# Probabilities transposed in paired halves of 64 rows, and both score pairs in one group

**Profile.** The page is one execution under the profiler, slowest core; times in us unless marked ns, Lnnn a source line. Parts: engine busy times, 40 slices in busy tenths (PEclk is TensorE's granted clock), DMA queues, the critical chain, the costliest instruction groups (busy, mean ns, idle before and its releaser), DMA issues.

```text
span 3873.2 us, 121911 instructions
## 1 busy us (share of the span) xinstructions
PE 3760.9 (97%) x29700; PEld 3103.0 (80%) x29700; DVE 3497.5 (90%) x15831; ACT 3306.3 (85%) x9345; POOL 2829.3 (73%) x4324
## 2 busy tenths in 40 slices
PE   6889999999999999999999999999999999999997
PEld 3368888888888888888888888888888888888886
DVE  9969999999999999999999999999999999999997
ACT  7988888888888888888888888888888888888885
POOL 7957777777777777777777777777777777777775
PEclk9999999999999999999999999999999999999998
DMA  6510000000000000000000000000000000000000
GB/s 194 175 32 19 18 19 19 19 19 18 19 18 19 19 19 19 18 19 18 19 19 19 19 18 19 18 19 19 19 19 18 19 18 19 19 19 19 18 19 12
DMA packets 111719, 104.84 MB, mean 27 GB/s; under 512 B 10544, under 2 KB 110912, under 8 KB 111552
## 3 DMA queue, kind: packets, MB, share of 16 engines
q1 hardware_dynamic: 111680, 104.40, 8.6%
HBM read 69.75 MB, written 34.60 MB: 27 GB/s over the span
## 4 chain that ended last, share of the span: by engine, by line
PE 89%; ACT 6%; issue 3%; DVE 1%; POOL 0%; DMA 0%; ACTq 0%; SPq 0%; DVEq 0%; POOLq 0%
PE bank L456 41%; PE bank L415 17%; PE bank L507 12%; PE bank L552 6%; PE bank L483 6%; PE bank L560 4%; ACT pT L684 4%; PE bank L436 1%; ACT xg L651 1%; ACT xt L658 0%; DVE bn L811 0%; ACTq L275 0%; DMA xg<-in_x_dram 0%; ACT tt_hi L734 0%; POOL ln L1043 0%
## 5 line engine op out<-in xcount | busy, mean ns | idle before, releaser
L670 ACT ACTIVATE prob<-prob,neg_max 128x256 f32<-128x256 f32 x2048 | 1019.8, 503 | 4.7 <-DVE neg_max L861 4.7
L861 DVE CUSTOM_DVE_ANT_0 prob<-bank,neg_bias 128x256 f32<-128x256 f32 x2048 | 797.0, 417 | 49.2 <-issue 46.1
L882 DVE TENSOR_TENSOR Y<-bank,wt 128x384 f32<-128x384 f32 (+1 forms) x1536 | 751.4, 506 | 24.4 <-PE bank L456 2.1
L684 ACT COPY pT<-bank 128x512 f32<-128x512 f32 x1024 | 596.5, 583 | 122.6 <-PE bank L415 122.6
L1087 POOL TENSOR_TENSOR Y<-Y 128x512 f32<-128x512 f32 x512 | 665.1, 1299 | 7.2 <-DVE Y L882 7.2
L677 ACT ACTIVATE prob<-prob,rsum 128x256 f32<-128x256 f32 x1536 | 666.4, 501 | 0.6 <-DVE rsum L869 0.6
L1101 POOL TENSOR_TENSOR rstd<-ve,neg_half 128x2 f32<-128x2 f32 x256 | 182.4, 712 | 606.6 <-DVE ve L938 606.6
L456 PE MATMUL bank<-we_hi,tt_hi 128*128 128x384 f32 (+1 forms) x1536 | 535.6, 349 | 31.9 <-DVE tt_lo L960 3.2
L415 PE MATMUL bank<-ident,prob 128*128 128x128 f32 x4096 | 545.8, 276 | 3.3 <-DVE prob L874 1.3
L507 PE MATMUL bank<-pT,v_s 128*64 128x256 f32 x4096 | 499.8, 386 | 0.0
L456 PE MATMUL bank<-we_hi,tt_lo 128*128 128x384 f32 (+1 forms) x1536 | 494.1, 322 | 0.0
(11 more groups left out here) (120 smaller groups left out, 10734.3 us busy)
## 6 DMA issues: line engine op xcount, KB each, us to landing
xg<-in_x_dram SPq DMA_DIRECT2D x32, 1024.0 KB, 5.7
xin<-in_x_dram SPq DMA_DIRECT2D x256, 128.0 KB, 2.0
out_dram<-outb SPq DMA_DIRECT2D x256, 128.0 KB, 1.7
pair_bias<-pb SPq DMA_DIRECT2D x128, 8.0 KB
neg_bias<-pair_bias SPq DMA_DIRECT2D x1, 896.0 KB, 5.4
stage_e<-in_L_ffn_expert_w_dram SPq DMA_DIRECT2D x1, 512.0 KB, 6.6
mask_q<-in_L_conv_mask_dram SPq DMA_DIRECT2D x1, 256.0 KB, 3.3
stage_w<-in_L_conv_Wq_dram SPq DMA_DIRECT2D x1, 128.0 KB, 8.3
```

The lines of the kernel that those rows point to most:

```text
L670: nc.scalar.activation(prob[:, h, a], prob[:, h, a], ACT.Exp, scale=-1.0, bias=neg_max[:, h, a:a + 1], accum_out=sums[:, h, a:a + 1])\
L684: nc.scalar.copy(pT[:, h], PT_BANK[h][:]).then_inc(pT_s[h], 1)
L861: V.tensor_tensor_reduce(prob[:, h, a], SC_BANK[h][:, a * L:(a + 1) * L], neg_bias[:, h, a], 1.0, 0.0, ALU.add, ALU.min, neg_max[:, h, a:a ...
L882: V.tensor_tensor(Y[:, buf, t, first * D:(first + num) * D].rearrange("p (e c) -> p e c", e=num), bank[:, 0:num * D].rearrange("p (e c) -> ...
```

**Timings so far.**

- time, median of three: 3876.93 us
- time of the profiled execution: 3875.02 us
- its span: 3873.2 us
- TensorE busy (matmul): 3760.9 us, 97%
- TensorE busy (weight load): 3103.0 us, 80%
- VectorE busy: 3497.5 us, 90%
- ScalarE busy: 3306.3 us, 85%
- GpSimd busy: 2829.3 us, 73%
- chain that ended last: PE 89%, ACT 6%, issue 3%, DVE 1%
- granted TensorE clock: 0.996

**Reference program.**

```python
# x: (256 rows, 256 positions, 128 channels), 4 heads of 64, 8 experts, 2 chosen
h = layernorm(layernorm(x)) * gamma + beta
q, k, v = h @ Wq * 64**-0.5, h @ Wk, h @ Wv          # per row: 256 x 4 heads x 64
s = k_q . q_v  + mask_bias[q, v] + pair_bias[row, v, head]
attention = softmax(s over v)                        # per row and head: 256 x 256
o = (attention @ v) * sigmoid(h @ Wu + bu)
x = x + (o @ Wo + bo) * mask
t = layernorm(x)
x = x + sum of the 2 best experts of t, weighted     # all 8 experts are computed
```

**Modification.** Each transpose of a 128 x 128 piece becomes two transposes of 64 rows x 128 columns, one on each half of the partitions, with the matching 64 x 64 part of the identity as the moving operand. The two halves go to two neighbouring PSUM banks; heads 0 and 2 share one pair of banks, heads 1 and 3 the other. ScalarE still makes one copy per head, which now reads 256 columns from each of two banks and puts runs of 64 columns in place, and it waits for both heads of the bank pair to be transposed. The scores of pair 0 move behind the second group of transposes, next to those of pair 1. To suit this, banks are dealt out anew, `probs_transposed` waits in an instruction of its own, ScalarE and VectorE do the sums and the normalisation of heads 3 and 1 earlier, ScalarE's copies of heads 2 and 0 come before `xt_f`, and VectorE makes `tt_lo` before any logits.

```diff
-        SC_BANK = (B[6], B[0], B[7], B[4])
-        PT_BANK = (B[3], B[1], B[6], B[2])
+        psum = ctx.enter_context(nc.psum_tensor("bank", [P, 8, 512], F32))
+        B = [psum[:, k] for k in range(8)]
+
+        SC_BANK = (B[4], B[0], B[7], B[6])
+        PT_BANKS = (psum[:, 3:5], psum[:, 1:3])
...
                 def probs_transposed(h, n):
-                    till(pe, prob_s[h], n)
-                    for a in range(T):
-                        for t in range(T):
-                            mm = transpose(PT_BANK[h][:, t * L + a * P:t * L + (a + 1) * P],
-                                           prob[:, h, a, t * P:(t + 1) * P])
+
+                    till_alone(pe, prob_s[h], n)
+                    for t in range(T):
+                        for a in range(T):
+                            col = ((h // 2 * T + t) * T + a) * HALF
+                            for k in range(2):
+                                part = slice(k * HALF, (k + 1) * HALF)
+                                mm = nc.tensor.transpose(PT_BANKS[h % 2][:, k, col:col + HALF],
+                                                         prob[part, h, a, t * P:(t + 1) * P], ident[part, part])
                     mm.then_inc(pt_ready[h], 1)
...
-                    turn(1, (pT_s[2], n[2]), (yc_s[1], n[3] - 1), (lgt_s[0], n[1] - 1), (lgt_s[1], n[1] - 1))
-                    turn(1, (qlo_s, n[1]), (lgt_s[2], n[1] - 1), (lgt_s[3], n[1] - 1))
-                    scores(0, n[1])
                 if on[2]:
...
                     probs_transposed(3, n[2])
...
                     probs_transposed(1, n[2])
                 if on[3]:
...
                         mm = transpose(TT_BANK[:, t * P:(t + 1) * P], tn[:, t])
                     mm.then_inc(tt_ready, 1)
                 if on[1]:
+                    turn(2, (pT_s[0], n[2]), (pT_s[2], n[2]), (yc_s[1], n[3] - 1), (lgt_s[0], n[1] - 1),
+                            (lgt_s[1], n[1] - 1))
+                    turn(1, (qlo_s, n[1]), (lgt_s[2], n[1] - 1), (lgt_s[3], n[1] - 1))
+                    scores(0, n[1])
...
                     scores(1, n[1])
...
                 def probs_out(h, n):
                     till(act, pt_ready[h], n)
+                    till(act, pt_ready[(h + 2) % H], n)
                     till(act, pv_ready[h // 2], n - 1)
-                    nc.scalar.copy(pT[:, h], PT_BANK[h][:]).then_inc(pT_s[h], 1)
+                    cols = slice(h // 2 * L, (h // 2 + 1) * L)
+                    nc.scalar.copy(pT[:, h].rearrange("p (x k j) -> p k x j", k=2, j=HALF),
+                                   PT_BANKS[h % 2][:, :, cols].rearrange("p k (x j) -> p k x j", j=HALF))\
+                        .then_inc(pT_s[h], 1)
```

More of the change, by code:

```diff
@@ L40, in metaformer_kernel @@
     T = L // P
+    HALF = P // 2
     BLK = HC // P
@@ L68, in metaformer_kernel @@
         bias_rows = nc.dram_tensor("pair_bias", (ROWS // 2, H, T * L), F32, kind="Internal").ap()
-        B = [ctx.enter_context(nc.psum_tensor(f"bank{k}", [P, 512], F32)) for k in range(8)]
-        SC_BANK = (B[6], B[0], B[7], B[4])
-        PT_BANK = (B[3], B[1], B[6], B[2])
+        psum = ctx.enter_context(nc.psum_tensor("bank", [P, 8, 512], F32))
+        B = [psum[:, k] for k in range(8)]
+        SC_BANK = (B[4], B[0], B[7], B[6])
+        PT_BANKS = (psum[:, 3:5], psum[:, 1:3])
         XT_BANK = B[5]
@@ L84, in metaformer_kernel @@
         WB_BANK = B[7]
-        EC_BANK = (B[1], B[6])
+        EC_BANK = (B[1], B[4])
         EA_BANK = (B[7], B[2])
-        EB_BANK = (B[1], B[4])
+        EB_BANK = (B[1], B[6])
         ident = sb("ident", [P, P])
@@ L540, in step2 @@
                     experts(EB_BANK[1], 1, EXC, EXC * D, eb_ready[1], n[4])
-                    turn(1, (gated_s, n[2] - 1), (ttlo_s, n[3] - 1), (pT_s[0], n[2] - 1), (thu_s, n[1] - 1),
-                            (wT_s, n[4] - 1))
+                    turn(1, (gated_s, n[2] - 1), (ttlo_s, n[3] - 1), (pT_s[0], n[2] - 1), (pT_s[2], n[2] - 1),
+                            (thu_s, n[1] - 1), (wT_s, n[4] - 1))
                     till(pe, wt_s, n[4])
@@ L563, in step2 @@
                     turn(1, (wT_s, n[4]), (gated_s, n[2] - 1), (ttlo_s, n[3] - 1), (pT_s[0], n[2] - 1),
-                            (thu_s, n[1] - 1))
+                            (pT_s[2], n[2] - 1), (thu_s, n[1] - 1))
                     project_rows(U_BANK, wu, range(BLK), u_ready, n[1])
                 if on[4]:
-                    turn(1, (klo_s, n[0] - 1), (pT_s[3], n[2] - 1), (ya_s[1], n[4] - 1))
+                    turn(1, (klo_s, n[0] - 1), (pT_s[1], n[2] - 1), (pT_s[3], n[2] - 1), (ya_s[1], n[4] - 1))
                     experts(EA_BANK[1], 1, 0, EXC * D, ea_ready[1], n[4])
@@ L580, in step2 @@
                 if on[2]:
-                    turn(1, (yc_s[1], n[3] - 1), (lgt_s[0], n[1] - 1), (lgt_s[1], n[1] - 1), (pT_s[2], n[2] - 1))
+                    turn(1, (yc_s[1], n[3] - 1), (lgt_s[0], n[1] - 1), (lgt_s[1], n[1] - 1),
+                            (pT_s[0], n[2] - 1), (pT_s[2], n[2] - 1))
+                    turn(1, (thu_s, n[1]), (wT_s, n[4]), (gated_s, n[2] - 1), (ttlo_s, n[3] - 1),
+                            (pT_s[0], n[2] - 1), (pT_s[2], n[2] - 1))
                     probs_transposed(2, n[2])
-                    turn(1, (thu_s, n[1]), (wT_s, n[4]), (gated_s, n[2] - 1), (ttlo_s, n[3] - 1),
-                            (pT_s[0], n[2] - 1))
                     probs_transposed(0, n[2])
                 if on[4]:
-                    turn(1, (yc_s[0], n[3] - 1), (pT_s[1], n[2] - 1), (yb_s[0], n[4] - 1))
+                    turn(1, (yc_s[0], n[3] - 1), (pT_s[1], n[2] - 1), (pT_s[3], n[2] - 1), (yb_s[0], n[4] - 1))
                     experts(EB_BANK[0], 0, EXC, EXC * D, eb_ready[0], n[4])
@@ L599, in step2 @@
                     mm.then_inc(v_ready, 1)
-                    turn(1, (pT_s[2], n[2]), (yc_s[1], n[3] - 1), (lgt_s[0], n[1] - 1), (lgt_s[1], n[1] - 1))
-                    turn(1, (qlo_s, n[1]), (lgt_s[2], n[1] - 1), (lgt_s[3], n[1] - 1))
-                    scores(0, n[1])
                 if on[2]:
-                    turn(1, (ya_s[1], n[4]), (klo_s, n[0] - 1), (pT_s[3], n[2] - 1))
+                    turn(1, (ya_s[1], n[4]), (klo_s, n[0] - 1), (pT_s[1], n[2] - 1), (pT_s[3], n[2] - 1))
+                    turn(1, (yb_s[0], n[4]), (yc_s[0], n[3] - 1), (pT_s[1], n[2] - 1), (pT_s[3], n[2] - 1))
                     probs_transposed(3, n[2])
-                    turn(1, (yb_s[0], n[4]), (yc_s[0], n[3] - 1), (pT_s[1], n[2] - 1))
                     probs_transposed(1, n[2])
                 if on[3]:
-                    turn(1, (pT_s[0], n[2]), (thu_s, n[1]), (wT_s, n[4]), (gated_s, n[2] - 1), (ttlo_s, n[3] - 1))
+                    turn(2, (pT_s[0], n[2]), (pT_s[2], n[2]), (thu_s, n[1]), (wT_s, n[4]), (gated_s, n[2] - 1),
+                            (ttlo_s, n[3] - 1))
                     till(pe, tn_s, n[3])
@@ L621, in step2 @@
                 if on[3]:
-                    turn(1, (pT_s[1], n[2]), (yb_s[0], n[4]), (yc_s[0], n[3] - 1))
+                    turn(2, (pT_s[1], n[2]), (pT_s[3], n[2]), (yb_s[0], n[4]), (yc_s[0], n[3] - 1))
                     experts(EC_BANK[0], 0, 2 * EXC, 2 * D + E, ec_ready[0], n[3])
-                    turn(2, (lgt_s[0], n[1]), (lgt_s[1], n[1]), (pT_s[2], n[2]), (yc_s[1], n[3] - 1))
+                    turn(2, (lgt_s[0], n[1]), (lgt_s[1], n[1]), (pT_s[0], n[2]), (pT_s[2], n[2]), (yc_s[1], n[3] - 1))
                     experts(EC_BANK[1], 1, 2 * EXC, 2 * D + E, ec_ready[1], n[3])
                 if on[2]:
-                    turn(1, (ttlo_s, n[3]), (pT_s[0], n[2]), (thu_s, n[1]), (wT_s, n[4]), (gated_s, n[2] - 1))
+                    turn(1, (ttlo_s, n[3]), (pT_s[0], n[2]), (pT_s[2], n[2]), (thu_s, n[1]), (wT_s, n[4]),
+                            (gated_s, n[2] - 1))
                     attend(1, n[2])
@@ L634, in step2 @@
                 if on[0]:
-                    turn(1, (pT_s[3], n[2]), (ya_s[1], n[4]), (klo_s, n[0] - 1))
+                    turn(2, (pT_s[1], n[2]), (pT_s[3], n[2]), (ya_s[1], n[4]), (klo_s, n[0] - 1))
                     project_rows(K_BANK, wk, range(0, 1), k_ready[0], n[0])
@@ L703, in step2 @@
                     exps(1, 1, n[2])
+                    exps(3, 1, n[2])
                     norm_probs(0, n[2])
@@ L714, in step2 @@
                 if on[2]:
-                    exps(3, 1, n[2])
+                    norm_probs(3, n[2])
+                    norm_probs(1, n[2])
+                    probs_out(2, n[2])
+                    probs_out(0, n[2])
                 if on[0]:
@@ L721, in step2 @@
                         .then_inc(xtf_s, 1)
[L722 to L727, removed]
                 if on[3]:
@@ L735, in step2 @@
                 if on[2]:
+                    probs_out(3, n[2])
                     probs_out(1, n[2])
@@ L897, in step2 @@
                     weigh(EC_BANK[1], (off - 4) % 2, 1, 2 * EXC, 2, ec_ready[1], yc_s[1], n[4])
+                if on[2]:
```

(9 more changed lines are left out.)

**Outcome.** The kernel now needs 8.7% more time.

The changed kernel takes 4213.51 us (median of four, 4210.71 to 4217.05) against 3877.19 us: a ratio of 1.0868, 95% interval 1.0849 to 1.0887. It is slower by 336 us.

What follows compares the result with a forecast made beforehand. TensorE was taken to bound the second pass; 0.86 us saved less 0.3 for changeovers gave some 0.55 us per step, 140 us over 256 steps, about a third lost to new waits: 3785 us, range 3720 to 3920.

Steps and rivals of the forecast that it cites:

- Halves run side by side, 60 to 65 ns per pair: Probability transposes on TensorE: two half transposes, loads included, overlap on the two partition halves, estimated at 60 to 65 ns per pair.
- 1.0 us per step instead of 1.86: TensorE's sixteen probability transposes of a step: 1.0 us as half pairs, where whole ones cost up to 1.86 us.
- Three changeovers between whole and half rows instead of two add 0.3 us: TensorE, around two transpose groups and one score group: three visits per step instead of two, adding about 0.3 us.
- the sum: TensorE's net gain: 0.86 less 0.3, some 0.55 us per step, or 140 us over 256 steps.
- About a third is lost to new waits: VectorE gets its scores later and in one batch, so about a third of the 140 us gain goes to new waits.
- the copies move as many elements as before: ScalarE's copies of transposed probabilities: same number of elements as before; no cost was given.
- VectorE leaves little room: VectorE in the second pass: 12.95 us busy per step of 14.2 us, about 9% of slack, so new waits expected.
- The rival that was named, halves no faster than whole ones (3950 us): TensorE's half pairs stay at 116 ns, extra changeover costs 0.3 us a step: about 3950 us; slower overall had chance 0.24.

**Why the prediction was wrong.**

**The main cause.** The change was slower, not faster, because it came with two moves in the order of work that each put a late operation in front of one that TensorE needs. On ScalarE, `xt_f` (the copy that frees the bank which V needs) went behind the normalisation of two heads and two copies of transposed probabilities: put alone into the kernel before, with whole transposes, this order around `xt_f` made it 4259.8 us instead of 3877.2. On TensorE, the scores of the first pair of heads went behind the transposes of the expert input, with VectorE's logits behind `tt_lo` (the low half of that input): alone in the kernel before, this made it 4093.2 us instead of 3875.2. With both moves taken back (but for one of ScalarE's copies, which the halves need early) and the halves, their banks and their copies kept, the kernel took 3934.9 us: 279 of the 336 us lost came with the moves, and some 60 with the halves in that order. In the changed kernel the longer of the two loops sets the step: TensorE waited 1.31 us for `xt_f` before V in the step looked at, and 338.0 us in all, where it had been 3.8. With `xt_f` made earlier the changed kernel took 4067.2 us instead of 4213.5; that wait was gone, and the second loop took over. The two losses do not add: 383 us and 218 us alone, 351 us together (4227.9 us less 3877.2, with whole transposes).

**"Halves run side by side, 60 to 65 ns per pair": right.** A group of four pairs takes 0.46 us and one of eight 0.71, so a pair costs 62 ns.

**"1.0 us per step instead of 1.86": the right sign, twice too large.** The 1.86 was one group of eight whole transposes, 0.93 us, taken twice; the other group of a step took 0.80 us (2013.14 to 2013.94), so 1.73 was to be had. The halves take 0.64 us per group, 1.28 a step, since the first pair of a group costs more than the later ones: 0.64 us less eight pairs of 62 ns leaves 0.14. The saving against the kernel before is 0.45 us, not 0.86.

**"Three changeovers between whole and half rows instead of two add 0.3 us": too large.** The two transposes ahead of the first group take 0.31 us up to the halves, where it was 0.21, and the two behind the second group 0.37 where it was 0.31; some 0.16 us. The entry from V costs the 0.21 us that the entry into the scores cost before, and the 0.22 us between the first scores and the transposes are gone, since both pairs of scores now stand together. Only against whole transposes in the same new order do the halves' boundaries add as much, 0.28 us a step. The Trainium skill (TensorEngine Tiling (Array Packing), Key Properties) says that changing the tiling mode drains the engine. The added tenths are in line with that but do not prove it: V after its wait shows 0.23 us between its first and second matmul (1999.66 and 1999.89), where 0.11 is usual, without a change of mode. So TensorE's own work did get shorter, as the sum had it, by less: outside the stretch in front of V the step became 0.30 us shorter, small new waits included, where 0.55 had been forecast.

**"About a third is lost to new waits": the step that failed.** The prediction took the new order as a detail that takes a share off the gain. It saw new waits on VectorE alone; of ScalarE it said that the copies move as many elements as before, and so put ScalarE's new order at nothing. A wait need not scale with the gain: here it is what is left of a chain of work when the time available for it is used up. This could have been read from the kernel before. From the end of U, TensorE had about 2.5 us of other work until V (2012.04 to 2014.55); the new order gave ScalarE, in the same stretch, 0.84 us of tanh, 1.71 of normalisation, two copies of 0.58 and 0.56 of `xt_f`: 4.27 us by their durations, some 3.8 where each starts before the last has ended. In the trace after it is 3.86 us against 2.6. The deficit is over 1.2 us a step, more than the 0.55 that the sum hoped for and more than twice the 0.45 by which the transposes got shorter. What the runs showed in place of "a third of the gain": the waits cost the whole gain and 336 us besides.

**"VectorE leaves little room": right direction, wrong reason.** VectorE was not full after the change: 243.63 us busy of 288, against 262.75 before. It stood idle in front of the logits (0.85 and 0.22 us in a step of the run with `xt_f` early), since its order is fixed and first the expert input and then the scores came late, and then everything behind them was late.

**The rival that was named, halves no faster than whole ones (3950 us), was not the one that came true.** Against whole transposes in the same new order the halves gained: 4213.5 us against 4227.9, and 4067.2 against 4090.3 with `xt_f` early. These 14 and 23 us are small because little was to be had: against whole transposes in the same order the halves take 0.40 us a step off the two groups and 0.28 go into the boundaries, which leaves some 31 us over 256 steps. In the old order the halves lost, 3934.9 us against 3875.2: two heads then share two banks, both copies must be out before the scores of the first pair, and TensorE waits for probabilities (0.22 us a step, 57.8 in all) and for copies (0.27 us, 69.1 in all). That part of the cost was read from one trace; no run parted it further, and none tried the new banks with whole transposes in the old order.

**What to carry to other kernels.**

When a change moves operations on an engine with a fixed order, add up, for each moved operation, the work that now stands between its release and it on its own engine, and set that against what the waiting engine has to do in the meantime; do this before the gain of the faster instruction is counted. In this kernel, with TensorE, ScalarE and VectorE 85 to 97% busy, two moves each closed a loop longer than the step, and together they cost no more than the longer one alone; so take such moves back one at a time, and then all, before the faster instruction is judged. A layout that ties two heads to two banks lets both banks come free only with the later copy. Here the waits that came with it (127 us of TensorE in the old order) were more than the shorter transposes gave; how much of them is the layout's was not shown.

**What was not expected of the hardware.**

Two half transposes with 64 columns cost 62 ns as a pair, as forecast, though each needs a load of 128 columns that lasts 138 ns: 592 such loads were 21.2 us busy, so several are in work at a time. What was not expected is that, against whole transposes in the same order, the boundaries to the work around them took back 0.28 of the 0.40 us a step that the two groups of halves saved. ScalarE's copy of the same 512 columns out of two banks into runs of 64 took 591 ns on the mean, against 583 ns out of one bank.
